# Second normalization and gate inside the attention's block, outputs added in pairs of batches

**Profile.** The page is one execution under the profiler, slowest core; times in us unless marked ns, Lnnn a source line. Parts: engine busy times, 40 slices in busy tenths (PEclk is TensorE's granted clock), DMA queues, the critical chain, the costliest instruction groups (busy, mean ns, idle before and its releaser), DMA issues. The chain is left out here.

```text
span 1724.2 us, 32589 instructions
## 1 busy us (share of the span) xinstructions
PE 1440.1 (84%) x12048; PEld 631.8 (37%) x12048; DVE 1305.3 (76%) x1950; ACT 1146.6 (67%) x1651; POOL 604.8 (35%) x913
## 2 busy tenths in 40 slices
PE   2579999999798947479999999457999999979894
PEld 1212222223677944112222223321222222367793
DVE  7499999997653237899999996749999999755223
ACT  5648898897433424358888887565888888743241
POOL 5442233232144544522332331253233233115453
PEclk9869999999698977779999999687999999969897
DMA  8622222211023741522222210062222221102475
GB/s 231 219 74 59 73 74 71 68 55 23 1 73 120 214 128 47 186 77 59 74 70 69 73 48 23 1 219 77 59 73 71 70 73 48 23 1 76 127 221 160
DMA packets 102456, 151.07 MB, mean 88 GB/s; under 512 B 23471, under 2 KB 71871, under 8 KB 101558
## 3 DMA queue, kind: packets, MB, share of 16 engines
q1 hardware_dynamic: 91178, 139.45, 26.2%
q0 software_dynamic: 11136, 9.72, 1.9%
HBM read 98.41 MB, written 51.26 MB: 87 GB/s over the span
## 5 line engine op out<-in xcount | busy, mean ns | idle before, releaser
L966 DVE TENSOR_REDUCE maxes<-f_att_ring 128x2 f32<-128x1024 f32 x512 | 605.6, 1220 | 25.3 <-PE f_att_ring L849 3.3
L1015 ACT ACTIVATE f_att_probs<-f_att_ring 128x1024 f32<-128x1024 f32 x512 | 518.3, 1025 | 60.0 <-PE f_att_ring L870 52.1
L890 PE MATMUL f_att_ps_o<-f_att_probs,v 128*9 128x256 f32 x4096 | 317.8, 383 | 3.4 <-DVE f_att_inverse L956 3.2
L966 DVE TENSOR_REDUCE maxes<-a_att_ring 128x2 f32<-128x1024 f32 x256 | 302.9, 1220 | 13.4 <-PE a_att_ring L849 2.4
L1015 ACT ACTIVATE a_att_probs<-a_att_ring 128x1024 f32<-128x1024 f32 x256 | 259.4, 1025 | 31.9 <-PE a_att_ring L870 27.9
L849 PE MATMUL f_att_ring<-k_stack,q_stack 48*128 48x512 bf16 x1024 | 206.6, 402 | 69.3 <-PEq L1520 35.2
L870 PE MATMUL f_att_ring<-q_stack,k_stack 51*128 51x512 bf16 x1024 | 201.8, 391 | 1.9 <-DVE maxes L966 1.9
L890 PE MATMUL a_att_ps_o<-a_att_probs,v 128*9 128x256 f32 x2048 | 160.2, 386 | 1.7 <-DVE a_att_inverse L956 1.6
L1335 ACT ACTIVATE f_moe_hidden<-f_moe_psh,f_moe_weights 128x256 f32<-128x256 f32 x184 | 76.8, 470 | 125.9 <-PE f_moe_psh L1282 125.1
L849 PE MATMUL a_att_ring<-k_stack,q_stack 48*128 48x512 bf16 x512 | 103.6, 404 | 36.4 <-PEq L461 19.4
L1492 POOL DMA_INDIRECT done_dram<-f_moe_rows_out,f_moe_row_token x92 | 90.4, 983 | 104.9 <-DVE f_moe_rows_out L1454 90.9
(11 more groups left out here) (198 smaller groups left out, 1893.3 us busy)
## 6 DMA issues: line engine op xcount, KB each, us to landing
f_moe_weights<-in_mlp SPq DMA_DIRECT2D x46, 578.0 KB, 3.9
q_stack<-q_dram SPq DMA_DIRECT2D x96, 96.0 KB
k_stack<-k_dram SPq DMA_DIRECT2D x96, 96.0 KB
v<-v_dram SPq DMA_DIRECT2D x24, 288.0 KB, 6.2
q_dram<-f_proj_part SPq DMA_DIRECT2D x16, 384.0 KB, 3.1
k_dram<-f_proj_part SPq DMA_DIRECT2D x16, 384.0 KB, 3.3
q_stack<-q_dram SPq DMA_DIRECT2D x96, 64.0 KB
k_stack<-k_dram SPq DMA_DIRECT2D x96, 64.0 KB
```

Of the source, the lines that this page charges most:

```text
L890: last = pe.matmul(ps_o[32 * g:32 * g + VW, j % 2, q], v_sb[b % 2][:, kt, 4 * j + g, :], probs[:, (8 * j + 2 * kt + g // 2) % PROBS, g % 2 ...
L966: dve.tensor_reduce(by_pair[:, quarter, :, c], ring_slot("queries", r * UNITS + w), AX.X, ALU.max).then_inc(q_maxed, 1)
L1015: act.activation(probs[:, v % PROBS], ring_slot("keys", b * UNITS + v), ACT.Exp, scale=SCALE).then_inc(exp_done, 1)
```

**Starting point.**

| | us |
|---|---|
| median of three runs (lowest, highest) | 1728.71 (1727.09, 1730.79) |
| the profiled execution's own time | 1725.93 |
| its span in the profile | 1724.2 |
| TensorE matmul busy | 1440.1 (84%) |
| VectorE busy | 1305.3 (76%) |
| ScalarE busy | 1146.6 (67%) |
| GpSimd busy | 604.8 (35%) |
| mean granted TensorE clock, share of 2.4 GHz | 0.911 |

**Task.**

```python
def _L0_ffn_ref(x, ...):
    xn = _ln(x, ln1_g, ln1_b)
    ...
    ctx = jnp.einsum('bhqk,bkhd->bqhd', attn, v).reshape(b, s, d)
    x = x + ctx @ Wo + bo                 # output projection, added to x
    xn2 = _ln(x, ln2_g, ln2_b)            # second normalization
    xt = xn2.reshape(b * s, d)
    probs = jax.nn.softmax(xt @ gate_w, axis=-1)     # gate, 8 experts
    ...                                              # one expert per token, and one shared MLP
    coef = jax.nn.softmax(xt @ coef_w + coef_b, axis=-1)
    ff = moe_out * coef[:, 0:1] + rm * coef[:, 1:2]
    return x + ff.reshape(b, s, d)

x = x + 0.5 * _L0_ffn_ref(_layernorm(x), ...)
x = x + _L0_attn_ref(_layernorm(x), ...)
x = x + 0.5 * _L0_ffn_ref(_layernorm(x), ...)
```

**Modification.**

`normalize` no longer opens its own block after the attention of a feed-forward layer: it is called from within `attend`, shares its block, takes three banks of the attention's ring for its transposes in place of six banks of its own, and puts its gate products into the bank `ps_l`, which the attention uses as `ps_o`. VectorE's adds of batches 2 to 7 move from the end of the attention to just ahead of the statistics of the chunk that reads them, two batches a chunk. TensorE gives each of the first seven batches a bank of its own, and multiplies the last batch after them, as its four groups are all divided. The attention layer proper (`a0`) has no follower and adds its eight batches in order.

```diff
--- before.py
+++ after.py
@@ -216,7 +216,8 @@
         pool.memset(k.k_stack[i][m * ROW_TILE + 32:(m + 1) * ROW_TILE, :, :], 1.0).then_inc(cleared, 1)
 
 
-def normalize(k, stages, gain, bias, name, first=False, ps_gate=None, shared=None, memory=None):
+def normalize(k, stages, gain, bias, name, first=False, ps_gate=None, shared=None, memory=None,
+              ps=None, before_statistics=None, before_turns=None):
 
 
 
@@ -235,7 +236,8 @@
         def sb(n, shape):
             return ctx.enter_context(nc.sbuf_tensor(f"{name}_{n}", shape, F32))
 
-        ps = ctx.enter_context(nc.psum_tensor(f"{name}_ps", [P, RING, SEQ], F32))
+        if ps is None:
+            ps = ctx.enter_context(nc.psum_tensor(f"{name}_ps", [P, RING, SEQ], F32))
         n_st = len(stages)
         stats = sb("stats", [P, n_st * C, TC, 6])
         total, apart, var, sd, r, t, shift = (
@@ -303,6 +305,8 @@
         @block.tensor
         def _(pe):
             src = stages[-1][1]
+            if before_turns:
+                before_turns(pe)
             for c in range(C):
                 when_applied(pe, last_of[c])
                 for b in range(c * BC, (c + 1) * BC):
@@ -366,6 +370,8 @@
 
                 s, c = jobs[j]
                 src = stages[s][0]
+                if before_statistics:
+                    before_statistics(dve, c)
                 if s > 0:
                     when_applied(dve, first_of[c])
                 elif first:
@@ -685,7 +691,7 @@
     sp.dma_start(k.v_sb[par][:].rearrange("p t h w -> p (t h w)"), k.v_dram[b]).then_inc(sem, 16)
 
 
-def attend(k, loads, stores, w_out, w_groups, bias, dst, name):
+def attend(k, loads, stores, w_out, w_groups, bias, dst, name, ps_o=None, follow=None):
 
     nc = k.nc
     UNITS = 2 * HEADS
@@ -724,7 +730,8 @@
             return k.sem(f"{name}_{n}")
 
         ring = pb("ring", [P, 3, 2, SEQ])
-        ps_o = pb("ps_o", [P, 2, SEQ])
+        if ps_o is None:
+            ps_o = pb("ps_o", [P, 2, SEQ])
         probs = sb("probs", [P, PROBS, 2, SEQ])
         v_sb = k.v_sb
         o_sb = sb("o_sb", [P, GROUPS, SEQ])
@@ -757,7 +764,13 @@
 
         def out_bank(b):
 
-            return (ring[:, 2, 0], ring[:, 2, 1], ps_o[:, 0])[b % 3]
+            return ps_o[:, 1] if b == 6 else ring[:, b % 7 // 2, b % 7 % 2]
+
+        def add_output(dve, b):
+
+            d = dst[:, b * TPB:(b + 1) * TPB, :].rearrange("p t d -> p (t d)")
+            dve.wait_ge(out_multiplied, b + 1)
+            dve.tensor_tensor(d, d, out_bank(b), ALU.add).then_inc(out_added, 1)
 
         def units_of(r):
 
@@ -921,29 +934,24 @@
             pe.wait_ge(q_maxed, UNITS * BATCH)
             pe.wait_ge(exp_done, UNITS * BATCH)
             pe.wait_ge(g_inverted, GROUPS - 1)
-            def project_outputs(b):
-
+            for b in range(BATCH - 1):
+                if b == 2:
+                    spread_den(GROUPS - 1, ps_o[:, 1])
                 pe.wait_ge(o_free, b + 2)
-                if b >= 3:
-                    pe.wait_ge(out_added, b - 2)
+                if b == 6:
+                    pe.wait_ge(g_inverted, GROUPS)
                 for t in range(TPB):
                     at = b * SEQ + t * P
                     last = pe.matmul(out_bank(b)[:, t * P:(t + 1) * P], k.x_feat[:, at:at + P],
                                      w_out, start=True, stop=True)
                 last.then_inc(out_multiplied, 1)
-
-            for b in range(BATCH - 3):
-                if b == 2:
-                    spread_den(GROUPS - 1, ps_o[:, 1])
-                project_outputs(b)
-            for j in range(GROUPS):
-                pe.wait_ge(g_divided, j + 1)
-                for t in range(TPB):
-                    last = pe.matmul(ring[:, t // 2, t % 2, 0:P], o_sb[:, j, t * P:(t + 1) * P],
+            pe.wait_ge(out_added, 1)
+            pe.wait_ge(g_divided, GROUPS)
+            for t in range(TPB):
+                for j in range(GROUPS):
+                    last = pe.matmul(out_bank(BATCH - 1)[:, t * P:(t + 1) * P], o_sb[:, j, t * P:(t + 1) * P],
                                      w_groups[:, j, :], start=(j == 0), stop=(j == GROUPS - 1))
             last.then_inc(out_multiplied, 1)
-            for b in range(BATCH - 3, BATCH - 1):
-                project_outputs(b)
 
         @block.vector
         def _(dve):
@@ -974,19 +982,13 @@
 
             if bias is not None:
                 dve.wait_ge(biased, 1)
-            for n, b in enumerate((*range(BATCH - 3), BATCH - 1, BATCH - 3, BATCH - 2)):
-                if n == 2:
-                    divide_group(GROUPS - 1, ps_o[:, 1])
-                d = dst[:, b * TPB:(b + 1) * TPB, :]
-                dve.wait_ge(out_multiplied, n + 1)
-                if b == BATCH - 1:
-                    d = d.rearrange("p (i j) d -> p i j d", i=2)
-                    out = ring[:, 0:2, :, 0:P]
-                else:
-                    d = d.rearrange("p t d -> p (t d)")
-                    out = out_bank(b)
-                dve.tensor_tensor(d, d, out, ALU.add).then_inc(out_added, 1)
-            dve.wait_ge(out_added, BATCH)
+            for b in range(2):
+                add_output(dve, b)
+            divide_group(GROUPS - 1, ps_o[:, 1])
+            if follow is None:
+                for b in range(2, BATCH):
+                    add_output(dve, b)
+                dve.wait_ge(out_added, BATCH)
 
         @block.scalar
         def _(act):
@@ -1074,6 +1076,19 @@
                     split(r, 2)
                     split(r, 3)
             pool.wait_ge(o_free, BATCH)
+
+        if follow is not None:
+            def add_outputs(dve, c):
+
+                for b in range(max(2 * c, 2), 2 * c + 2):
+                    add_output(dve, b)
+                dve.wait_ge(out_added, 2 * c + 2)
+
+            def banks_free(pe):
+
+                pe.wait_ge(out_added, 4)
+
+            follow(block, ctx, ring[:].rearrange("p a b s -> p (a b) s")[:, 1:4], add_outputs, banks_free)
 
 
 def mixture(k, z, ps_l, first, out, name):
@@ -1524,10 +1539,15 @@
         waits = normalize(k, [(k.x_tok, k.y_tok), (k.y_tok, z)], k.ln[:, 0:1], k.ln[:, 1:2],
                           f"{name}_ln1", first, shared=block, memory=memory)
         stores = project(k, False, loads, f"{name}_proj", block, *waits)
-    attend(k, loads, stores, k.w_o[:], k.w_o_by_group[:, 0], k.b_o, k.y_tok, f"{name}_att")
     with k.nc.sbuf_tensor(f"{name}_z2", [P, TILES, D + 1], F32) as z:
         with k.nc.psum_tensor(f"{name}_psl", [P, 2, SEQ], F32) as ps_l:
-            normalize(k, [(k.y_tok, z)], k.ln[:, 2:3], k.ln[:, 3:4], f"{name}_ln2", ps_gate=ps_l[:, 0, :])
+            def normalize_outputs(block, memory, ps, before_statistics, before_turns):
+                normalize(k, [(k.y_tok, z)], k.ln[:, 2:3], k.ln[:, 3:4], f"{name}_ln2", ps_gate=ps_l[:, 0, :],
+                          shared=block, memory=memory, ps=ps, before_statistics=before_statistics,
+                          before_turns=before_turns)
+
+            attend(k, loads, stores, k.w_o[:], k.w_o_by_group[:, 0], k.b_o, k.y_tok, f"{name}_att", ps_l,
+                   normalize_outputs)
             mixture(k, z, ps_l, first, out, f"{name}_moe")
     k.end_layer()
```

**Predicted.** The prediction took VectorE, then TensorE, to bound the kernel where the change acts. Two feed-forward layers gain 2.0 to 2.4 us, the attention without follower loses 0 to 0.3: about -2 us, 1726.6 us, range 1722.5 to 1729.5.

**After the run.** The edit hardly moved the run time (-0.14%).

| | before | after |
|---|---|---|
| median of 20 runs (lowest, highest), us | 1728.09 (1723.71, 1733.56) | 1726.47 (1723.01, 1728.95) |
| ratio, 95% interval | | 0.9986 (0.9979 to 0.9992) |
| span of the profiled execution, us | 1724.2 | 1725.4 |

By the ratio the change makes the kernel 2.4 us faster (0.9986 of 1728 us; 1.4 to 3.6 us); the two medians lie 1.6 us apart. The two profiled executions stand the other way round, by 1.2 us. So no reading may rest on the two spans; stages are compared instead, from an event that both kernels have: the start of the last reciprocal of an attention, at 1504.64 us before and 1505.83 us after.

The account below looks back on a forecast made before the run.

Parts of the forecast that it names:

- from the first gate multiplication, released by VectorE's copy of batch 1: Feed-forward layers, after attention: the gate starts upon VectorE's copy of batch 1, so 1.0 to 1.2 us earlier.
- three pairs of adds: VectorE's adds ahead of that copy: 5.2 us shrink to 3 x 1.28 = 3.8 us plus about 0.1 a pair.
- only move: Gate on TensorE: its 17 us at 1.2 GHz start earlier but get no shorter.
- the new order of the output products: Attention layer without a follower: the last product moves behind the division and costs 0 to 0.3 us.
- The clock fell as forecast: TensorE before the gate: about 5 us idle, clock falls again; staying at 2.4 GHz, up to 9 us a layer, 7%.
- The first chunk was ready early: Normalization after attention: first chunk ready about 4 us earlier, a gain melting away as later chunks carry the adds.
- The ring of three banks: PSUM banks for the normalization's transposes: the smaller ring should bind nowhere, since TensorE is late by then.
- the way to be slower that had been named: Transposes wait for copies queued behind adds; each layer's gate starts 2 us later, for 1733 us; slower overall 0.09.

**Why the prediction was right in its total and wrong in a step.**

**The total.** Forecast were 2 us of gain and 1726.6 us; measured were 1726.47 us and a ratio of 0.9986 (0.9979 to 0.9992), 2.4 us. The size is a sum of a gain that was put at under half its value and losses that were not seen, and it is right by luck in that.

**The main cause of the outcome.** The kernel is faster because VectorE now makes the chunk of tokens that the gate waits for ready before it has done all its adds. In each of the two feed-forward layers the stage from the attention's last reciprocal to the experts shrank from 39.20 to 36.54 us, 5.3 us in all. The gate's products wait for chunk 1 (batches 2 and 3) to be normalized and turned, and with the adds in pairs VectorE makes chunk 1 ready with four of six adds done instead of all. With adds 6 and 7 moved one chunk forward alone, the experts started at 37.73 us; with all six adds ahead of the first statistics, at 38.88; with the new order of products and a block of its own, at 39.39. So of the 2.7 us the late pair is 1.2, the earlier pairs another 1.15, and having normalization and gate inside the attention's block (the joined block) 0.5, of which the new order takes 0.2 back. Most of the 5.3 us is lost again behind the stage, as told below.

**The step that failed: "from the first gate multiplication, released by VectorE's copy of batch 1".** The forecast worked out how much earlier that copy would come (1.0 to 1.2 us; measured 1.3) and took the gate, and with it the experts, to come earlier by as much. The trace of before shows the copy at 1525.47 and the product at 1526.39, and the forecast took the one for the cause of the other. But the copy's end (1526.27) lay close to the end of the transposes of chunk 1, which stand ahead on TensorE (1524.63 + 1.97 = 1526.60), and these were what the gate waited for: the gate's first products are of batch 0, which ScalarE had copied by 1525.24. In the kernel before, in the changed one and with adds 6 and 7 moved forward, the gate starts 0.2 us ahead of the modelled end of those transposes; VectorE's copy of batch 1 starts 0.9 us ahead of the gate, 0.4 us behind it, and 0.9 us ahead. When adds 6 and 7 were moved forward, the copy came 19.36 us after the reciprocal instead of 19.50 and the gate at 20.28 instead of 19.10. Hence the forecast charged three pairs of adds to the gate, where only two stand ahead of chunk 1's readiness, and gave 1.0 to 1.2 us a layer for 2.67.

**The loss that was not in the sum: the clock behind the stage.** The forecast had TensorE's 17 us at 1.2 GHz "only move", so that what the stage gains the kernel gains. In the traces the full clock does not come back earlier with the shorter stage: from the last reciprocal it is 42.1 and 42.4 us in the changed kernel and 42.2 to 42.3 in two executions of the kernel before. So the experts, which begin 2.7 us earlier, work 5.5 and 5.9 us at half clock in place of 3.0 to 3.1, and the first product of the expert loop comes 68.8 and 69.1 us after their start in place of 67.4 to 67.6. The next stretch of half clock then also reaches further into the expert loop (5.1 us in place of 3.7 to 3.8 in the last layer). From the experts' start to their last product the changed kernel's layers took 157.7 and 158.2 us, those of before 155.8 on average: 4.4 us of the 5.3 are lost there. About 1.3 of them stand also in layers with the new order of products and a block of their own (156.4 us on average); the other 3 go with the earlier start. The same lateness, 5.4 and 6.0 us, showed in the two kernels that had the joined block in one layer only, in that layer and not in the other; with the adds of four batches ahead it was 4.0 and 4.3 us, with all six ahead 3.3 and 3.6.

**The smaller loss: the new order of the output products.** The forecast gave it 0 to 0.3 us, in the middle layer alone. With that order alone, normalization and gate in their own block, the kernel took 1730.47 us, 1.0014 of before: 2.4 us slower (0.9 to 4.0). Its trace shows 0.2 us at the end of each of three attentions, since the last batch's four products (3.74 us before) now all follow the last division, and about 1.0 us between the start and the last product of the experts in the two layers. The experts' code is the same, and no run shows why they take longer; in one of the two layers the clock came back 6.1 us after their start. TensorE's idle time put down to "issue" in the expert loop's first products is 1.1 us over the changed kernel's page and 0.8 before, which doesn't carry it. The remaining 0.8 us are within the interval.

In the changed kernel's trace the parts add up: -5.3 from the stages, +0.2 from the middle attention and +4.4 behind the stages is -0.7 us, and its span is 0.6 us shorter than that of the unchanged kernel run again. The twenty runs say more, -2.4 us (-3.6 to -1.4), and over the kernel with the new order alone the joined block gained 4.8 us, uncertain by some 2, where the stages have 5.7. So the 0.7 to 2.9 us between the trace and the runs are open: a trace is one execution, and no run shows how often the clock takes this course.

**What held.** The clock fell as forecast: TensorE was idle 4.8 us (forecast about 5) and the gate ran at 1.2 GHz, for 16.9 us (forecast 17, unchanged). The first chunk was ready early (its transposes 3.9 us earlier, forecast about 4), and this early start did shrink towards the later chunks. The ring of three banks bound nowhere. Of the way to be slower that had been named, copies queued behind the adds that hold up the gate, only the first half happened: VectorE's first copy came 4.5 us behind its transposes (before 1.9), and TensorE did not wait for it.

**What the two spans seemed to say.** The profiled executions, 1724.2 before and 1725.4 after, say the change costs 1.2 us. The unchanged kernel run again had a span of 1726.0 us, with a half clock of 3.4 us in all three attentions where its first trace had one. Each such dip in a feed-forward layer's attention goes with 1.5 us more from the last maximum to the last reciprocal (27.24 against 25.76), and with 2.6 us more over the whole attention (346.8 to 347.3 us in twelve cases, 344.5 to 344.6 in the four without a dip). So a span can differ by more than the change is worth before the changed stage begins.

**What to carry to other kernels.**

An engine that takes its work in order waits for the last event ahead in its queue, not for the one that ended nearest in time: when two candidates end within half a microsecond of each other, write down what each instruction needs and which pair of work it stands behind before charging a delay to it. Work that must be done somewhere in a pipelined stage is best put behind the hand-over that the next engine waits for: here adds in pairs, the last behind chunk 1's readiness, gained 2.3 us of a stage's 2.7, and removing the barrier 0.5, less 0.2 for the new order that it needed. Then follow the gain to the end of the kernel: here the full clock came back no earlier, and by the experts' last product 0.5 us of the 2.7 were left in each layer of the changed kernel's trace. And where a change is worth two or three microseconds of 1700, compare stages from a common event and run a control; two single spans can have the wrong sign.

**What the runs showed of the hardware.**

- The clock can fall behind a short idle. TensorE waits 1.6 us for a reciprocal near the end of an attention. In the 3.4 us ahead of the dip TensorE was busy 1.81 us, and the clock was at 0.50 in the next 3.4 us though TensorE was busy throughout. The first trace of before has the same 1.81 us busy in a stretch of the same length at the same place of the attention (1482.7 to 1486.1 us), and the clock stayed at 1.00 in the next 3.4 us. The same code gets either, from one execution to the next. The Trainium skill (TensorE: Matmul & The Clock Gate, section "What's actually happening") says that the window over which activity is judged is free-running and not reset by a kernel's start. The traces agree: the same kernel had one dip in one execution and three in another.
- The gate products, 128x10 each, kept TensorE busy without a gap for 16.9 us, and the clock stayed at 1.2 GHz; behind the gate, with the experts' 128x512 products, it came back after 2.9 to 6.1 us in eight traces.
- The return of the clock did not follow the end of the gate: it came 41.7 to 42.6 us after the attention's last reciprocal in fifteen of sixteen layers, while the experts began 36.5 to 39.4 us after it.
- That delay has a price in rows: with the return 2.9 to 3.1 us after the experts' start, the first scatter came 21.1 to 21.3 us after that start; with 3.3 to 4.3 us, 21.4 to 21.8; with 5.4 to 6.1 us, 22.4 to 22.8. Each microsecond of later return costs half a microsecond there.
